# First routed layer: windows of 32 rows, two groups a turn, and 16 places for owners' matrices

## What was changed

A window has 32 rows in place of 64, so the buffer has 2048 rows: 8 groups of own windows and 8 of further rows. Each group holds four tiles, each multiplied with 32 stationary columns. There are 31 further tiles in place of 15, and the table that finds their owners has 31 x 31 entries in place of 15 x 31. There are 16 places for owners' matrices; GpSimd fills tiles 1 to 27, and VectorE the last four. TensorE takes two groups a turn: both hidden turns, both up products, the turns of the next two, both down products. Two buffers hold the turned rows and the turned hidden values, where there were three. The loads' cuts follow from the sizes (4, 4 and 8 groups in place of 8, 8 and 8), and the stores take 8, 4, 2 and 2 groups in place of 8, 8, 6 and 2.

```diff
-WINDOW = 64
+WINDOW = 32
 WINDOWS = 32 * WINDOW + B * S
...
-    BUFFERS = 8
+    BUFFERS = 16
...
         self.rows = w[:, 0:WINDOWS]
         self.first, self.groups, self.owners = 32 // n, WINDOWS // P, B * S // WINDOW - 1
-        self.stage = [old[:, i * 768:(i + 1) * 768] for i in range(5)] + [w[:, at:at + 768] for at in (3072, 9216, 9984)]
+        others = [dict(k.loads)[name] for name in ("l0a", "l1s")] + [k.tops, k.xnT, k.xn, k.small[:, 1024:2048]]
+        self.stage = [old[:, i * 768:(i + 1) * 768] for i in range(5)] + [
+            w[:, at:at + 768] for at in (2048, 2816, 7168, 9216, 9984)] + [t[:, 0:768] for t in others]
+        assert len(self.stage) == self.BUFFERS
+        f = self.first
+        self.order = list(range(2 * f))
+        self.parts = ((8, 0, 8), (12, 8, 12), (14, 12, 14), (16, 14, 16))
...
-        self.xT = [take(P) for _ in range(3)]
+        self.xT = [take(P) for _ in range(2)]
         self.sg = [take(256) for _ in range(2)]
         self.h = [take(256) for _ in range(2)]
-        self.hT = [take(256) for _ in range(3)]
-        assert at <= 7168
+        self.hT = [take(256) for _ in range(2)]
+        assert at <= 6144
...
-    ends = (a.first // 2, a.first, a.groups - 2, a.groups)
-
     def pool_part(pool):
-        pool.wait_ge(stored.handle, at[0] + 16 * len(ends))
+        pool.wait_ge(stored.handle, at[0] + 16 * len(a.parts))
...
     def store(sp, i):
-        part = slice(0 if i == 0 else ends[i - 1], ends[i])
+        part = slice(*a.parts[i][1:])
         sp.dma_start(windows.rearrange("(t p) d -> p t d", p=P)[:, part, :],
                      a.rows.rearrange("p (t d) -> p t d", d=D)[:, part, :]).then_inc(stored.handle, 16)
...
-    n, first, groups = P // WINDOW, a.first, a.groups
+    n, first, order = P // WINDOW, a.first, a.order
+    pairs, groups = len(order) // 2, len(order)
...
+    last = a.owners - 3
...
+    def place(tile):
+        return a.stage[(tile - 1) % a.BUFFERS]
+
+    def matrices(i, m):
+        g = order[i]
+        tile = (g - first) * n + m
+        return wm[:, g * n + m, :] if g < first else place(tile) if tile else wm[:, 0, :]
+
+    def freed(tile):
+
+        return order.index(first + (tile - a.BUFFERS) // n) + 1
+
+    def owners(kind, tile, m):
+        _, values = nc.values_load_multi_w_load_instructions(
+            a.owni[0:1, tile - 1:tile - 1 + m], engines=(kind,), min_val=0, max_val=31,
+            skip_runtime_bounds_check_because="route_windows() makes the table of sums of comparisons")
+        return values
...
+            def turn(i):
+                wait_group(pe, order[i])
+                if i >= 2:
+                    wait(pe, xkept, i - 1)
+                pe.transpose(k.ps[:, i % 2, 0:P], rows[:, order[i], :], c["ident"]).then_inc(turned.handle, 1)
+
...
+            def up_product(i):
+                wait(pe, xkept, i + 1)
+                if i >= 2:
+                    wait(pe, hid, i - 1)
+                if order[i] >= first:
+                    tile = (order[i] - first) * n + n - 1
+                    if tile < a.owners:
+                        wait(pe, staged, tile)
+                    else:
+                        wait(pe, staged2, 4)
+                for m in range(n):
+                    at = slice(m * WINDOW, (m + 1) * WINDOW)
+                    ins = pe.matmul(k.ps[at, 2 + i % 2, :], a.xT[i % 2][:, at], matrices(i, m)[:, 0:512], start=True,
                                     stop=True)
                 ins.then_inc(up.handle, 1)
...
+            def down_product(i):
+                wait(pe, hkept, i + 1)
+                if i >= 2:
+                    wait(pe, ykept, i - 1)
                 for f in range(2):
-                    for i in range(n):
-                        at = slice(i * WINDOW, (i + 1) * WINDOW)
-                        ins = pe.matmul(k.ps[at, 6 + g % 2, 0:P], a.hT[g % 3][:, f * P + i * WINDOW:f * P + (i + 1) * WINDOW],
-                                        matrices(g, i)[:, 512 + f * P:512 + (f + 1) * P], start=f == 0, stop=f == 1)
+                    for m in range(n):
+                        at = slice(m * WINDOW, (m + 1) * WINDOW)
+                        ins = pe.matmul(k.ps[at, 6 + i % 2, 0:P], a.hT[i % 2][:, f * P + m * WINDOW:f * P + (m + 1) * WINDOW],
+                                        matrices(i, m)[:, 512 + f * P:512 + (f + 1) * P], start=f == 0, stop=f == 1)
                 ins.then_inc(down.handle, 1)
...
-            for g in range(groups + 2):
-                if g < groups:
-                    up_product(g)
-                if g + 2 < groups:
-                    turn(g + 2)
-                if 1 <= g < groups + 1:
-                    turn_hidden(g - 1)
-                if g >= 2:
-                    down_product(g - 2)
+            for p in range(pairs + 1):
+                if p >= 1:
+                    turn_hidden(2 * p - 2)
+                    turn_hidden(2 * p - 1)
+                if p < pairs:
+                    up_product(2 * p)
+                    up_product(2 * p + 1)
+                if p + 1 < pairs:
+                    turn(2 * p + 2)
+                    turn(2 * p + 3)
+                if p >= 1:
+                    down_product(2 * p - 2)
+                    down_product(2 * p - 1)
...
+            for p in range(pairs + 1):
+                if p >= 1:
+                    keep_hidden(2 * p - 2)
+                    keep_hidden(2 * p - 1)
+                if p < pairs:
+                    silu(2 * p)
+                    silu(2 * p + 1)
...
+            owner = owners(mybir.EngineType.DVE, last, 4)
             keep_x(0)
             keep_x(1)
-            for g in range(groups + 2):
-                if g + 2 < groups:
-                    keep_x(g + 2)
-                if g < groups:
-                    wait(dve, silud, g + 1)
-                    if g >= 2:
-                        wait(dve, hturned, g - 1)
-                    dve.tensor_tensor(a.h[g % 2], k.ps[:, 2 + g % 2, 256:512], a.sg[g % 2], ALU.mult).then_inc(hid.handle, 1)
-                if g >= 2:
-                    wait(dve, down, g - 1)
-                    dve.tensor_copy(rows[:, g - 2, :], k.ps[:, 6 + g % 2, 0:P]).then_inc(ykept.handle, 1)
+            for p in range(pairs + 1):
+                if p < pairs:
+                    hidden(2 * p)
+                if p + 1 < pairs:
+                    keep_x(2 * p + 2)
+                    keep_x(2 * p + 3)
+                if p < pairs:
+                    hidden(2 * p + 1)
+                if p >= 1:
+                    keep_y(2 * p - 2)
+                    keep_y(2 * p - 1)
+                    if 2 * p == freed(last):
+                        for tile in range(last, a.owners + 1):
+                            dve.tensor_copy(place(tile), wm[:, owner[tile - last], :]).then_inc(staged2.handle, 1)
 
...
-            for tile in range(1, a.owners + 1):
+            for tile in range(1, last):
                 if tile % 8 == 1:
-                    m = min(8, a.owners + 1 - tile)
-                    _, owner = nc.values_load_multi_w_load_instructions(
-                        a.owni[0:1, tile - 1:tile - 1 + m], engines=(mybir.EngineType.Pool,), min_val=0, max_val=31,
-                        skip_runtime_bounds_check_because="route_windows() makes the table of sums of comparisons")
+                    owner = owners(mybir.EngineType.Pool, tile, min(8, last - tile))
                 if tile > a.BUFFERS:
-                    wait(pool, down, first + (tile - a.BUFFERS) // n + 1)
-                pool.tensor_copy(a.stage[(tile - 1) % a.BUFFERS], wm[:, owner[(tile - 1) % 8], :]).then_inc(staged.handle, 1)
+                    wait(pool, down, freed(tile))
+                pool.tensor_copy(place(tile), wm[:, owner[(tile - 1) % 8], :]).then_inc(staged.handle, 1)
 
         @block.sync
         def _(sp):
-            for i, end in enumerate(ends):
-                wait(sp, ykept, end)
+            for i, part in enumerate(a.parts):
+                wait(sp, ykept, part[0])
                 store(sp, i)
     for sig in (turned, xkept, up, silud, hid, hturned, hkept, down, ykept):
         sig.done += groups
-    staged.done += a.owners
+    staged.done += last - 1
+    staged2.done += 4
```

More of the change, by code:

```diff
@@ L40 @@
 CONSTS = [("ident", 128), ("count_ge", 128), ("ones", 128), ("headmask2", 2),
-          ("cosq", 256), ("sinq", 256), ("rot", 128), ("expdesc", 32), ("tile_end", 15), ("neghalf", 8), ("euler", 8),
+          ("cosq", 256), ("sinq", 256), ("rot", 128), ("expdesc", 32), ("tile_end", 31), ("neghalf", 8), ("euler", 8),
           ("ident64", 64), ("blockmask", 2), ("keyscale", 8), ("keybias", 8), ("keybias1", 2), ("densel", 64)]
@@ L2237, in wait_rows, with walk_windows @@
         eng.wait_ge(back[t].handle, at[1] + 16)
-    stored.done += 16 * len(ends)
+    stored.done += 16 * len(a.parts)
     for b in back:
         b.done += 16
-    return pool_part, store, wait_rows, ends
```

(69 more changed lines are left out.)

## The computation

```python
    def _L1_ffn_ref(hidden_states, gate_w, shared_gate_w, shared_up_w, shared_down_w, routed_gate_w, routed_up_w, routed_down_w):
        H = 128
        I = 256
        E = 32
        ...
        logits = x @ gate_w
        topk_ids = jnp.argmax(logits, axis=-1)
        topk_val = jnp.max(logits, axis=-1)
        scores = jax.nn.sigmoid(topk_val)[:, None]
        xs = x * scores
        tokens_per_expert = jnp.zeros((E,), jnp.int32).at[topk_ids].add(1)
        order = jnp.argsort(topk_ids)
        sorted_x = xs[order]
        g = _grouped_mm(sorted_x, routed_gate_w, tokens_per_expert)
        u = _grouped_mm(sorted_x, routed_up_w, tokens_per_expert)
        d = _grouped_mm(jax.nn.silu(g) * u, routed_down_w, tokens_per_expert)
        inv = jnp.argsort(order)
        routed_out = d[inv]
        return (shared_out + routed_out).reshape(b, s, h)
```

## Baseline

| what | value |
|---|---|
| median of 3 runs | 564.38 us (563.62 to 564.41) |
| the profiled execution's own time | 563.61 us |
| span of the profile | 561.8 us |
| PE busy | 465.0 us (83%) |
| DVE busy | 332.6 us (59%) |
| ACT busy | 192.7 us (34%) |
| POOL busy | 108.9 us (19%) |
| mean granted TensorE clock | 0.907 of full speed |
| walk, first product's start to last kept result | 205.12 to 255.81 us of the span |

### Profiler output for the unedited kernel

The page is one execution under the profiler, slowest core; times in us unless marked ns, Lnnn a source line. Parts: engine busy times, 40 slices in busy tenths (PEclk is TensorE's granted clock), DMA queues, the critical chain, the costliest instruction groups (busy, mean ns, idle before and its releaser), DMA issues. The chain is left out here.

```text
span 561.8 us, 8321 instructions
## 1 busy us (share of the span) xinstructions
PE 465.0 (83%) x3040; PEld 296.6 (53%) x3044; DVE 332.6 (59%) x917; ACT 192.7 (34%) x417; POOL 108.9 (19%) x101
## 2 busy tenths in 40 slices
PE   7898869978999679994869889979997999706960
PEld 5454625466778244443535555646665555506960
DVE  4646759967886434443775756667666635633532
ACT  3452000044641114332317358322225363322530
POOL 6100110031442550034330110031002000250005
PEclk8999879989999779997689999989998999855995
DMA  4996000070000040113090000000000000011012
GB/s 148 369 420 272 1 1 1 0 221 4 1 1 1 25 126 1 39 38 99 19 418 41 1 2 0 2 0 2 0 1 1 2 1 1 0 37 38 1 39 75
DMA packets 15031, 34.41 MB, mean 61 GB/s; under 512 B 976, under 2 KB 12368, under 8 KB 14096
## 3 DMA queue, kind: packets, MB, share of 16 engines
q1 hardware_dynamic: 13968, 31.80, 15.2%
q0 software_dynamic: 1024, 2.10, 1.3%
HBM read 28.65 MB, written 5.24 MB: 60 GB/s over the span
## 5 line engine op out<-in xcount | busy, mean ns | idle before, releaser
L1053 DVE RECIPROCAL work<-ps 128x256 f32<-128x256 f32 x16 | 28.1, 1756 | 43.3 <-PE ps L996 43.3
L136 PE MATMUL ps<-idle 128*128 128x256 bf16 x265 | 47.2, 325 | 5.6 <-DVE x L565 4.5
L878 POOL TENSOR_TENSOR small<-small,consts 128x4 f32<-128x4 f32 (+2 forms) x15 | 14.8, 990 | 172.1 <-DVE small L850 131.4
L1046 DVE TENSOR_REDUCE tops<-ps 128x16 f32<-128x1024 f32 (+1 forms) x32 | 38.9, 1224 | 14.2 <-PE ps L960 13.6
L1098 ACT ACTIVATE work<-ps 128x1024 f32<-128x1024 f32 x32 | 32.1, 1023 | 27.4 <-PE ps L982 27.3
L136 PEld LDWEIGHTS ps<-idle 128*128 128x128 bf16 x265 | 31.0, 120 | 14.5 <-DVE x L565 7.2
L1553 DVE SCALAR_TENSOR_TENSOR x<-ps,work,x 128x128 f32<-128x128 f32 x128 | 33.8, 343 | 6.7 <-PE ps L1529 6.5
L1529 PE MATMUL ps<-wmoe,xnT 128*128 128x512 f32 x64 | 31.1, 642 | 1.4 <-PEq L1488 1.4
L2442 DVE TENSOR_TENSOR work<-ps,work 128x512 f32<-128x512 f32 x22 | 15.2, 691 | 22.3 <-ACT work L2433 22.3
L2433 ACT ACTIVATE work<-ps 128x512 f32<-128x512 f32 x22 | 13.1, 597 | 41.2 <-PE ps L2411 41.2
L1090 ACT ACTIVATE wmoe<-ps 32x128 f32<-32x128 f32 x64 | 17.1, 268 | 24.2 <-PE ps L969 23.6
(11 more groups left out here) (361 smaller groups left out, 1007.8 us busy)
## 6 DMA issues: line engine op xcount, KB each, us to landing
wmoe<-moe_in SPq DMA_DIRECT2D x1, 10752.0 KB, 37.1
wmoe<-moe_in SPq DMA_DIRECT2D x1, 4128.0 KB, 17.3
l1a<-l1a_in SPq DMA_DIRECT2D x1, 2113.5 KB, 11.8
wmoe<-l2f_in SPq DMA_DIRECT2D x1, 1945.0 KB, 7.7
wmoe<-moe_in SPq DMA_DIRECT2D x1, 1536.0 KB, 7.1
windows_in<-zero SPq DMA_DIRECT2D x1, 1536.0 KB, 11.9
work<-windows_in SPq DMA_DIRECT2D x3, 512.0 KB, 5.5
wmoe<-l0f_in SPq DMA_DIRECT2D x1, 1232.0 KB, 5.4
```

Source lines behind the costliest of these rows:

```text
L136: pe.matmul(k.ps[:, bank, col:col + 256], k.idle[:, 0:P], k.idle[:, 0:256], start=True, stop=True)
L1046: dve.tensor_reduce(tops[:, t, :, 0:a.per], k.ps[:, 2 * (t % 2):2 * (t % 2) + 2, :].rearrange("p n (g m s) -> p (n g) m s", g=2, m=a.per), ...
L1053: dve.reciprocal(a.inv[:, b % 2, :], k.ps[:, 5, 0:S]).then_inc(inverted.handle, 1)
```

## Expected

TensorE was taken to bound the kernel where the change acts. The terms -9.5 - 3 + 6.6 + 1 = -4.9 us, and about 1.5 us more for better overlap, led to 558.0 us, range 553.5 to 563.0 us.

## Measured

The edit saved 1.4% of the run time.

The changed kernel takes 555.33 us (median of 4 runs, 554.19 to 556.51), against 564.0 us for the kernel before (4 runs, 561.12 to 564.41). The ratio is 0.9857, with a 95% interval of 0.9817 to 0.9898: 1.4% faster. The profiled execution is the longest of the four (556.51 us), so the spans differ by less than the medians, 7.4 us against 8.7 us.

The account below looks back on a forecast made before the run.

Parts of the forecast that it names:

- the steady part: Middle of the walk: 16 groups at up to 2.3 us take 36.8 us where 24 took 46.3 us, 9.5 us less.
- the walk's end: After the walk's last up products: the longer drain was to cost 1 us.
- the order of two groups a turn: In the walk: should hide part of the waits between dependent steps, an estimated 3 us less.
- the copies: Late in the walk: pairs wait for seven, then four copies of owners' matrices, 6.6 us more after what is covered.
- The up products: In each group: eight records of 32 columns, four tiles side by side, take 1.07 us against 1.03 us.
- The down products: In each group: 16 records in place of eight, at 67 ns each, take 1.07 us against 0.66 us.
- The further 1.5 us: In the walk: about 1.5 us less where copies overlap with the products better than the summed terms assume.
- The start of the walk: First part of the walk: TensorE's half-clock start of about 6 us stays as it is.
- A fall after the waits: Slower side: idle TensorE falls to half clock, last three pairs at half speed, dearer down records, 568 us; slower 0.07.
- The owner table: Ahead of the walk: the larger table delays the scatter by about 1.2 us.
- the smaller first load: At the walk's start: about returns the 1.2 us by which the larger owner table delays the scatter.

## Looking back

### Why the prediction held, and where its terms missed

**The main cause.** A window of 32 rows in place of 64 cuts the walk from 24 groups to 16, and a group of four experts costs what a group of two did: 1.91 us against 1.93 us. Products with 32 stationary columns run four side by side: the records of four tiles started within 0.02 us of each other. With one group a turn, eight up records of 32 columns took 1.04 us, where four of 64 columns had taken 1.03 us; sixteen down records took 0.65 us, where eight had taken 0.66 us. That is worth 24 x 1.93 - 16 x 1.91 = 15.8 us. The walk became 8.8 us shorter, 50.7 to 41.9 us: GpSimd's copies of owners' matrices for the tiles from 17 on, which have to wait until a place comes free, took most of the rest. With these late copies left out the walk was 33.7 us, 17.0 us shorter than before; of the 1.2 us beyond 15.8 us, 0.9 us lie at the walk's end. The Trainium skill, page "TensorEngine Tiling (Array Packing)", section "Key Properties", says that tiles operate independently and can run weight loads and products in parallel; the equal times of twice as many records agree.

**Forecast and time.** 558.0 us was forecast, with a range of 553.5 to 563.0 us, and 555.33 us was measured. Direction and range held, but the nearness of the figures is in part luck. The terms of the forecast come to 6.4 us less; the walk became 8.8 us shorter, and four of these terms were off, two each way: the steady part gained 6.3 us more than forecast and the walk's end 1.9 us more, while the order of two groups a turn gained 3 us less and the copies cost 2.6 us more.

**The up products.** That they would cost the same for four experts as for two, 1.07 us against 1.03 us, held: two groups took 1.92 us, 0.96 us each.

**The down products: missed.** The prediction charged 67 ns for each of 16 down records, 1.07 us a group, taken from products with 256 moving columns. The down products have 128. Two groups' 32 records took 1.08 us, 34 ns each. This made the steady part 0.4 us a group too dear: 36.8 us for 16 groups, where 16 x 1.91 = 30.6 us was measured, 6.2 us less. The gain of the steady part was 15.8 us and not 9.5 us.

**Two groups a turn: missed.** It was to hide about 3 us of waits between dependent steps. In the kernel before, this order alone left a group at 1.92 us and the time was 0.3% longer (1.0008 to 1.0057), while the walk of its trace was 0.9 us shorter. In the changed kernel, going back to one group a turn, with three buffers in place of two, gave 549.19 us, 6 us less. TensorE was bound by its own stream in the steady part of both orders (busy for 16.20 of 16.20 us and for 18.00 of 18.00 us), so nothing was there to hide. What the order changes is the time between the product that frees a place and the product that needs the copy in it: TensorE was ready for the first late copy's product 0.8 us after the copies began instead of 1.7 us, and the products waited 6.1 us for copies instead of 2.8 us.

**The copies: the waits right, their whole cost not.** Waiting for seven and then for four copies of owners' matrices was priced at 5.5 - 1.5 = 4.0 us and 3.1 - 0.5 = 2.6 us. The waits were 1.7 + 2.0 = 3.7 us and 2.4 us, 6.1 us in all. Leaving these copies out shortened the part of the walk in which they run by 7.7 us, 1.6 us more than the waits; down products and hidden turns at a lower clock are 1.3 us of that (1.9 us in place of 1.1 us, and 1.12 us in place of 0.66 us). The further 1.5 us that the forecast took off, for copies that overlap with the products better, did not come: 5.1 us was charged in the end, and 7.7 us was the cost.

**The walk's end: missed, in sign.** A longer drain, the steps after the last up products, was to cost 1 us. From the up products of the last but one group to the last kept result it took 5.1 us in place of 6.0 us, 0.9 us less, with the late copies and without them. In the trace with one group a turn it took 5.75 us, so most of this seems to come from two groups a turn.

**The clock.** The start of the walk was to stay as it was, at half speed for about 6 us. The granted clock over the first 6.2 us was 0.72 of full speed in place of 0.50, but TensorE was busy for only 4.73 us of them, with waits of 0.84 and 0.58 us for VectorE, and the third group's up products came 6.15 us after the start in place of 5.89 us. A fall after the waits was named only for the slower side, with all three last pairs at half speed. It did fall after the first wait, to a mean of 0.78 and 0.72 of full speed in two stretches, between 2.4 and 1.2 GHz. Filling the waits with products that nothing uses held the clock full, but the walk shortened only by 0.7 us, since the next products waited for copies anyway.

**The small terms held.** The owner table cost 1.04 us against 1.2 us forecast, and the smaller first load returned 1.3 us.

**Open.** The walk with one group a turn is 6.4 us shorter. About 4.4 us of that lie after the tenth group's kept result, where 3.3 us less of waits for copies and the full clock explain it. About 2 us lie ahead, where that run had the full clock at the start and waited 0.3 us for VectorE, and the changed kernel had 0.72 and waited 1.4 us. The kernel before had 0.50 there with one group a turn, so the order alone doesn't decide the clock; what does was not settled, nor whether these 2 us belong to the order.

### What to carry to other kernels

Float32 products with 32 stationary columns ran side by side here at the price of half as many with 64, so halving the window left out a third of the groups at no cost for each that stayed; price such a product by rows of the same moving width. Count the latest moment at which a staging place comes free before batching turns: on an engine that was already bound by its own stream, grouping two steps hid nothing and left less work between the release of a place and its next use. A term for waits behind copies can be read from the copies' own rows, and here it came within 0.5 us of the waits seen; what follows a wait has to be added, here 1.6 us. A total that comes out near says little of its terms: check each against the trace.

### What the runs showed of the hardware that was not expected

Copies of 128 x 768 float32 on VectorE and GpSimd slow each other. The rows of the changed kernel:

```profile
241.32 1.17 DVE L2403 COPY tops<-wmoe 128x768 f32 x1
242.03 1.15 POOL L2414 COPY l0a<-wmoe 128x768 f32 x1
242.42 1.17 DVE L2403 COPY xnT<-wmoe 128x768 f32 x1
...
243.51 0.54 DVE L2403 COPY xn<-wmoe 128x768 f32 x1
```

The last VectorE copy, when GpSimd had ended, took 0.54 us; those beside GpSimd's copies took 1.17 to 1.22 us. GpSimd's last took 1.15 us, where copies without VectorE's beside them took 0.83 us. In the run with one group a turn GpSimd had ended its last copy when three of VectorE's four began, and these took 0.54 to 0.55 us:

```profile
234.59 0.83 POOL L2404 COPY l0a<-wmoe 128x768 f32 x1
```

```profile
234.88 0.96 DVE L2393 COPY l1s<-wmoe 128x768 f32 x1
235.76 0.54 DVE L2393 COPY tops<-wmoe 128x768 f32 x1
236.22 0.55 DVE L2393 COPY xnT<-wmoe 128x768 f32 x1
236.69 0.55 DVE L2393 COPY xn<-wmoe 128x768 f32 x1
```

What sharing the eight copies bought in the changed kernel is small: they took from 239.25 to 244.05 us, 4.8 us, where GpSimd alone would need 8 x 0.78 = 6.2 us, an estimate from its copies without VectorE's beside them. By the same estimate the fourth copy, for which the next product waits, came 0.8 us later than it would have alone (at 243.18 us in place of 239.25 + 4 x 0.78 = 242.37 us). The Trainium skill, page "SBUF — State Buffer", section "Who interferes with whom", says that a VectorE copy in a two-port mode and a GpSimd operation take turns on one shared pair of ports, the other blocking fully; the added 0.63 us on VectorE, somewhat less than one GpSimd copy, fits that.
